# Group norm, stencil and 1x1 convolution on one core: the work on PSUM moved from VectorE to ScalarE, the pixel sums to TensorE

## The chip, the cores and the metric

The kernel runs on one core of a Trainium2 chip. The metric is the device time of one execution in microseconds (us); lower is better. A profile of one execution shows the core's engines: TensorE (PE in the rows, its weight loads PEld), VectorE (DVE), ScalarE (ACT), GpSimd (POOL), SyncE (SP), and a queue of 16 DMA engines that SP, and after the change ScalarE too, feed.

## What is computed

The reference, cut to what matters (x is 16 x 192 x 128 x 128, float32):

```
def layer(x, w, b):                       # w: 192 x 192, b: 192
    n = group_norm(x, groups=32, eps=1e-5)      # over 6 channels x 128 x 128
    lap = [[0,-1,0],[-1,4,-1],[0,-1,0]]         # per channel, zero padding
    out = n + depthwise_conv(n, lap)            # = 5 * here - four neighbours
    return x + conv1x1(out, w) + b
```

The kernel folds the norm into the rest: the stencil runs on raw x with a border that holds the group's mean, the 1x1 weights are multiplied by each channel's 1/deviation (`rstd`), and mean times weights goes into the bias.

## The kernel before

An image is split into its top and bottom half of 64 rows. Channels 0 to 127 of either half are stream 0 and 1 ("A"), channels 128 to 191 of both halves lie together on 128 partitions as stream 2 ("B", its bottom half on partitions 64 to 127). A **step** is 16 rows of the three streams, four steps an image; a **block** is 8 rows (128 x 3 x 1024 elements), eight blocks an image, numbered 0 to 7; a **tile** is half a block (512 columns). `ring` holds six steps, so loads run two steps and more ahead. Stores go out per block from the place in `ring` where the input stood.

All order is written out by hand, engine by engine, and held together by semaphores. For each block:

- VectorE: `neighbours_inside` (up + left into `q`, L468), `neighbour_sum` (`q` + shifted `q` into `z`, L481), `stencil` (5 * x - z, L490), and for the block before it `evacuate` (L500: PSUM `m1` + bias + x into `ring`, A's result). Each of the first three is two instructions, A and B.
- GpSimd: `neighbours_edges` writes the first and last column of `q` (L284, L285); VectorE's `neighbour_sum` waits for it.
- ScalarE: `carry` (last row of `q` to the first, L375), `evacuate` of B's two tiles (L383, PSUM `m2` + bias), and, between them, the sums of the next image: Square and Identity over 2048 elements a time with an accumulator (L328, 24 an image).
- TensorE: `mix_to_a` (L592 to L595) and `mix_to_b` (L607 to L610), fp32. L594 and L595 use 64 rows each, L609 and L610 64 columns each. L608 multiplies x by the identity, which adds x to B's result. A matmul runs as two passes, so the page counts it twice.

At the **seam** between two images (block 6 and 7 of the one) the sums become group means (`group_averages` on TensorE, L566 to L571), `mean`, border rows and deviation (ScalarE, GpSimd, VectorE), and the scaled weights of the next image, which must stand before its block 0 is multiplied. All loads and stores are issued by SP.

Of the kernel before, what the change touches and what calls it, by code (L numbers as in the profile page):

```python
# [15 lines left out]
GROUPS = 32  # L16
# [5 lines left out]

# [8 lines left out]
ROWS = SLOT_ROWS + 2  # L31
# [10 lines left out]
QW = W + 1  # L42

# [3 lines left out]

# [3 lines left out]
PREP = 6  # L51

def conv_preact_kernel(nc: bass.Bass, x, w_lhst, bias_cols, group_avg, identity, out):
    x_flat = x.rearrange("b c h w -> b c (h w)")
    out_flat = out.rearrange("b c h w -> b c (h w)")
# [3 lines left out]
    with ExitStack() as ctx:  # L60
# [6 lines left out]
        def sem(name):  # L67
# [3 lines left out]
        q = sb("q", [P, STREAMS, SUB_ROWS + 1, QW])  # L71
        z = sb("z", [P, 2, STREAMS, SUB])

        unused = sb("unused", [P, SLOT_ROWS * W], U8)
        w_raw = sb("w_raw", [P, WTS])
        wts = sb("wts", [P, WTS])
        gavg = sb("gavg", [P, GAVG])
        ident = sb("ident", [P, P])

        pairs = sb("pairs", [P, 13, 2])  # L80
        (mean_square, square_mean, var, var_floor, var_eps, std, rstd0, rstd_sq, newton, newton_scaled, newton_factor,
         rstd, mean_rstd) = (pairs[:, n, :] for n in range(13))
        bias_raw = sb("bias_raw", [P, 2])
        bias = sb("bias", [P, 2])
        partials = sb("partials", [P, 2, STREAMS, STEPS])
        sums = sb("sums", [P, 2, 2])
        mean = sb("mean", [P, STREAMS])
        constants = sb("constants", [P, 3, 2])
        eps, minus_half, three_halves = (constants[:, n, :] for n in range(3))
# [8 lines left out]
        constants_ready = sem("constants_ready")  # L98
        loaded = [sem(f"loaded{k}") for k in range(STEPS)]
        first_loaded = [sem(f"first_loaded{t}") for t in range(2)]  # L100
        stored = sem("stored")
        partial_ready = sem("partial_ready")
        sums_ready = sem("sums_ready")
# [3 lines left out]
        prep_step = sem("prep_step")  # L107
        var_ready = sem("var_ready")
        var_floor_ready = sem("var_floor_ready")
        std_ready = sem("std_ready")  # L110
        rstd0_ready = sem("rstd0_ready")
        rstd_ready = sem("rstd_ready")
        mean_rstd_ready = sem("mean_rstd_ready")
        first_sums_ready = sem("first_sums_ready")
        q_inside_a_ready = sem("q_inside_a_ready")
        q_inside_b_ready = sem("q_inside_b_ready")
# [3 lines left out]
        weights_to_a_ready = sem("weights_to_a_ready")  # L120
        weights_to_b_ready = sem("weights_to_b_ready")
        bias_sums_ready = sem("bias_sums_ready")
        bias_ready = sem("bias_ready")
        q_edges_ready = sem("q_edges_ready")
        s_ready = sem("s_ready")
        s_a_ready = sem("s_a_ready")
        z_ready = sem("z_ready")
        m1_ready = sem("m1_ready")
        m2_ready = [sem(f"m2_ready{h}") for h in range(2)]
        m1_evacuated = sem("m1_evacuated")  # L130
        m2_evacuated = [sem(f"m2_evacuated{h}") for h in range(2)]

        def load_count(k):
            return 16 * (4 if k in (0, STEPS - 1) else 3)

        def landed(img, k):

            return load_count(k) * (img + 1) - (32 if k == STEPS - 1 else 0)  # L140

        STATS = 2 * STREAMS * STEPS

        CARRIES = SUBS - 1

        def slot(img, k, turn=0):

            base = ((img * STEPS + (k + turn)) % RING) * SLOT
            return ring[:, bass.ds(base, SLOT)].rearrange("p (t r c) -> p t r c", t=STREAMS, r=ROWS)

        def rows(img, s, first, count):

            r = 1 + (s * SUB_ROWS) % SLOT_ROWS + first
            return slot(img, s * SUB_ROWS // SLOT_ROWS)[:, :, r:r + count, :]

        def wait_past(engine, semaphore, count):

            if not isinstance(count, int) or count > 0:
                engine.wait_ge(semaphore, count)
# [3 lines left out]

        @block.sync
        def _(sp):
            def load(img, k):

                dst = slot(img, k)
                r0 = k * SLOT_ROWS - 1
                bot0 = 0 if k == 0 else 1  # L170
                bot1 = ROWS - 1 if k == STEPS - 1 else ROWS
                if 0 < k < STEPS - 1:
                    sp.dma_start(dst[:, 0:2, 1:ROWS, :].rearrange("p t r c -> p t (r c)"),
                                 x_half[img, 0:CA, :, (r0 + 1) * W:(r0 + ROWS) * W]).then_inc(loaded[k], 16)
                else:
                    own = isinstance(img, int) and img == 0 and k == STEPS - 1
                    top_loaded, bottom_loaded = first_loaded if own else (loaded[k], loaded[k])
                    sp.dma_start(dst[:, 0, 1:ROWS, :].rearrange("p r c -> p (r c)"),
                                 x_flat[img, 0:CA, (r0 + 1) * W:(r0 + ROWS) * W]).then_inc(top_loaded, 16)
                    sp.dma_start(dst[:, 1, bot0:bot1, :].rearrange("p r c -> p (r c)"),  # L180
                                 x_flat[img, 0:CA, (HALF + r0 + bot0) * W:(HALF + r0 + bot1) * W]
                                 ).then_inc(bottom_loaded, 16)
                sp.dma_start(dst[0:CB, 2, 1:ROWS, :].rearrange("p r c -> p (r c)"),
                             x_flat[img, CA:C, (r0 + 1) * W:(r0 + ROWS) * W]).then_inc(loaded[k], 16)
                sp.dma_start(dst[CB:P, 2, bot0:bot1, :].rearrange("p r c -> p (r c)"),
                             x_flat[img, CA:C, (HALF + r0 + bot0) * W:(HALF + r0 + bot1) * W]
                             ).then_inc(loaded[k], 16)

            def store(img, s, k=None):

                sp.wait_ge(m1_evacuated, img * SUBS + s + 1)
                src = rows(img, s, 0, SUB_ROWS)
                a, b = s * SUB, (s + 1) * SUB
                sp.dma_start(out_half[img, 0:CA, :, a:b],
                             src[:, 0:2, :, :].rearrange("p t r c -> p t (r c)")).then_inc(stored, 16)
                if k is not None:

                    before = k + RING - STEPS
                    sp.wait_ge(loaded[before % STEPS], landed(img + before // STEPS, before % STEPS))  # L200
                sp.wait_ge(m2_evacuated[1], img * SUBS + s + 1)
                sp.dma_start(out_half[img, CA:C, 0, a:b],
                             src[0:CB, 2, :, :].rearrange("p r c -> p (r c)")).then_inc(stored, 16)
                sp.dma_start(out_half[img, CA:C, 1, a:b],
                             src[CB:P, 2, :, :].rearrange("p r c -> p (r c)")).then_inc(stored, 16)

            def image(img, loads):
                for k in range(STEPS):
                    subs = SUBS // STEPS
                    for s in range(k * subs, (k + 1) * subs):  # L210
                        store(img, s, k if k in loads and s % subs == 0 else None)
                    if k in loads:

                        sp.wait_ge(stored, 48 * (img * SUBS + (k + 1) * subs))
                        ahead = k + RING
                        load(img + ahead // STEPS, ahead % STEPS)

            for t in range(RING):
                if t >= STEPS:

                    sp.wait_ge(loaded[t % STEPS], landed(0, t % STEPS))
                load(t // STEPS, t % STEPS)
                if t == 0:
                    sp.dma_start(w_raw[:, :], w_lhst).then_inc(consts_loaded, 16)
                    sp.dma_start(gavg[:, :], group_avg).then_inc(consts_loaded, 16)
                    sp.dma_start(ident[:, :], identity).then_inc(consts_loaded, 16)
                    sp.dma_start(bias_raw[:, :], bias_cols).then_inc(consts_loaded, 16)
            image(0, range(STEPS))
            with sp.Fori(1, B - 2) as img:
                image(img, range(STEPS))  # L230
            image(B - 2, range(RING - STEPS))
            image(B - 1, ())

            sp.wait_ge(stored, 48 * B * SUBS)

        @block.gpsimd
        def _(pool):
            def variance(img):
                pool.wait_ge(mean_square_ready, img + 1)  # L240
                pool.tensor_tensor(square_mean, mean[:, 1:3], mean[:, 1:3], ALU.mult).then_inc(prep_step, 1)
                pool.wait_ge(prep_step, img * PREP + 1)
                pool.tensor_tensor(var, mean_square, square_mean, ALU.subtract).then_inc(var_ready, 1)

            def reciprocal_std(img):

# [46 lines left out]
            def image(img, last=False):  # L293
                for s in range(1, SUBS):
                    neighbours_edges(img, s)
                if not last:
                    prepare(img + 1)
# [378 lines left out]
```

## Time and profile before

| | |
|---|---|
| device time, median of 3 runs | 1667.95 us (1667.69 to 1669.01) |
| span of the profiled execution, first to last instruction | 1665.4 us |
| busy: TensorE, VectorE, ScalarE, GpSimd | 93%, 96%, 60%, 23% of the span |
| HBM traffic | 415.7 MB, 250 GB/s over the span |

The profiled execution has no time of its own beside its span; the median of the runs is 2.55 us above that span. Times in rows count from the span's start. An engine's busy time says how long instructions ran on it, not whether anyone waited for them; what ends a wait is shown in brackets at the end of a row of the timeline.

### The profile page before, as it was taken

The page shows a single profiled execution, that of the slowest core. Times are in us where ns is not written, and L with a number is a line of the kernel's source. Part 1 is how long each engine was busy: PE and PEld are TensorE (multiplying, and loading weights), DVE is VectorE, ACT ScalarE, POOL GpSimd, SP SyncE.
Part 4 walks back from the last instruction along what each step waited for, and adds up shares of the span by engine and source line. Part 5 has one row for each costly group of instructions (what it writes and reads, how often), then busy time and mean ns, then how long its engine had stood idle before and what let it go on. Part 6 is the DMA issues. An engine that isn't in the chain of part 4 may idle for free.

```text
span 1665.4 us, 16993 instructions
## 1 busy us (share of the span) xinstructions
PE 1556.7 (93%) x4448; PEld 508.2 (31%) x4448; DVE 1600.0 (96%) x966; ACT 1001.4 (60%) x1322; POOL 387.4 (23%) x423
## 2 busy tenths in 40 slices
PE   0499999999999999999999999999999999999998
PEld 0133323333333333333333333333333333333322
DVE  5799999999999999999999999999999999999996
ACT  4476674748657476674747657475674648667311
POOL 0303114232221312114231221322114230231320
PEclk9999999999999999999999999999999999999999
DMA  9667778878777777868868777777878868777334
GB/s 315 206 222 259 265 241 274 273 236 274 260 250 273 261 256 255 272 238 274 274 236 275 258 253 272 258 261 252 269 243 273 273 238 275 255 262 267 127 114 151
DMA packets 84046, 415.93 MB, mean 250 GB/s; under 512 B 9920, under 2 KB 10304, under 8 KB 59456
## 3 DMA queue, kind: packets, MB, share of 16 engines
q1 hardware_dynamic: 84032, 415.77, 74.5%
q8 instruction: 6, 0.10, 0.0%
q14 instruction: 8, 0.07, 0.0%
HBM read 214.40 MB, written 201.33 MB: 250 GB/s over the span
## 4 chain that ended last, share of the span: by engine, by line
PE 40%; DVE 31%; issue 19%; ACT 5%; DMA 2%; DVEq 1%; SPq 1%; POOL 1%; ACTq 0%; POOLq 0%
DVE z L481 10%; DVE q L468 7%; PE m L607 7%; DVE ring L500 7%; PE m L609 7%; PE m L592 6%; PE m L594 6%; DVE z L490 6%; PE m L608 6%; PE m L593 5%; ACT unused L328 3%; DMA ring<-x_dram 2%; ACT q L375 1%; DVEq L468 1%; PE small L578 0%
## 5 line engine op out<-in xcount | busy, mean ns | idle before, releaser
L328 ACT ACTIVATE unused<-ring 128x2048 uint8 (+1 forms) x372 | 708.6, 1905 | 67.5 <-DMA ring<-x_dram 46.5
L481 DVE TENSOR_TENSOR z<-q 128x2048 f32<-128x2048 f32 (+1 forms) x256 | 437.5, 1749 | 27.3 <-POOL q L285 27.0
L490 DVE SCALAR_TENSOR_TENSOR z<-ring,z 128x2048 f32<-128x2048 f32 (+1 forms) x256 | 437.2, 1747 | 0.0
L468 DVE TENSOR_TENSOR q<-ring 128x2032 f32 (+3 forms) x256 | 433.9, 1735 | 0.0
L284 POOL TENSOR_TENSOR q<-ring,mean 128x24 f32<-128x24 f32 (+1 forms) x128 | 192.4, 1503 | 950.2 <-ACT q L375 945.3
L383 ACT ACTIVATE ring<-m,bias 128x512 f32 (+1 forms) x256 | 173.9, 683 | 252.5 <-PE m L610 252.1
L592 PE MATMUL m<-z,wts 128*128 128x512 f32 x512 | 287.3, 643 | 22.9 <-DVE ring L500 22.5
L500 DVE SCALAR_TENSOR_TENSOR ring<-m,bias,ring 128x2048 f32 (+1 forms) x128 | 299.7, 2341 | 8.9 <-PE m L595 8.9
L607 PE MATMUL m<-z,wts 128*128 128x512 f32 x512 | 290.0, 648 | 0.0
L594 PE MATMUL m<-z,wts 64*128 64x512 f32 x512 | 287.6, 641 | 0.0
L595 PE MATMUL m<-z,wts 64*128 64x512 f32 x512 | 287.5, 641 | 0.0
L609 PE MATMUL m<-z,wts 128*64 128x512 f32 x512 | 276.7, 622 | 0.0
L610 PE MATMUL m<-z,wts 128*64 128x512 f32 x512 | 276.7, 622 | 0.0
L608 PE MATMUL m<-ring,ident 128*128 (+1 forms) x512 | 265.7, 601 | 0.0
L593 PE MATMUL m<-z,wts 128*128 128x512 f32 x512 | 262.3, 594 | 0.0
L592 PEld LDWEIGHTS m<-z,wts 128*128 128x128 f32 x512 | 76.3, 188 | 215.4 <-issue 215.2
L375 ACT ACTIVATE q<-q 128x387 f32<-128x387 f32 x112 | 58.2, 520 | 133.6 <-DVE z L481 133.6
L608 PEld LDWEIGHTS m<-ring,ident 128*128 128x128 f32 x512 | 98.2, 192 | 123.8 <-issue 123.8
L593 PEld LDWEIGHTS m<-z,wts 128*128 128x128 f32 x512 | 97.6, 191 | 123.0 <-issue 123.0
L594 PEld LDWEIGHTS m<-z,wts 64*128 64x128 f32 x512 | 75.6, 185 | 194.9 <-issue 194.9
L607 PEld LDWEIGHTS m<-z,wts 128*128 128x128 f32 x512 | 76.2, 188 | 189.0 <-issue 188.7
L283 POOL TENSOR_TENSOR q<-ring 128x381 f32 (+1 forms) x16 | 59.5, 3719 | 267.9 <-ACT ring L344 201.9
(63 smaller groups left out, 590.2 us busy)
## 6 DMA issues: line engine op xcount, KB each, us to landing
out_dram<-ring SPq DMA_DIRECT2D x128, 1024.0 KB, 4.6
ring<-x_dram SPq DMA_DIRECT2D x32, 2176.0 KB, 8.6
out_dram<-ring SPq DMA_DIRECT2D x256, 256.0 KB, 4.8
ring<-x_dram SPq DMA_DIRECT2D x96, 544.0 KB, 10.3
ring<-x_dram SPq DMA_DIRECT2D x32, 1088.0 KB, 5.0
ring<-x_dram SPq DMA_DIRECT2D x16, 1152.0 KB, 7.8
ring<-x_dram SPq DMA_DIRECT2D x16, 1024.0 KB, 7.4
ring<-x_dram SPq DMA_DIRECT2D x16, 576.0 KB, 11.5
```

The costliest lines, as they stand in the source:

```text
L328: act.activation(unused[:, :], slot(img, k, RING * kind)[:, t, 1:1 + SLOT_ROWS, :].rearrange("p r c -> p (r c)"), ACT.Square if kind else ...
L468: dve.tensor_tensor(q[:, t, 1:SUB_ROWS + 1, 1:W], x9[:, t, 0:SUB_ROWS, 1:W], x9[:, t, 1:SUB_ROWS + 1, 0:W - 1], ALU.add).then_inc(ready, 1)
L481: dve.tensor_tensor(zs[:, t, :, :], q[:, t, 0:SUB_ROWS, 0:W], q[:, t, 1:SUB_ROWS + 1, 1:QW], ALU.add).then_inc(ready, 1)
L490: op = dve.scalar_tensor_tensor(out=zs, in0=here[:, t, :], scalar=5.0, in1=zs, op0=ALU.mult, op1=ALU.subtract)
L500: dve.scalar_tensor_tensor(out=dst, in0=m1[:, :, :, :].rearrange("p t h c -> p t (h c)"), scalar=bias[:, 0:1], in1=dst, op0=ALU.add, op1=A ...
L592: pe.matmul(m1[:, 0, h, :], w_aa, zt[:, 0, :], start=True, stop=False)
L593: pe.matmul(m1[:, 1, h, :], w_aa, zt[:, 1, :], start=True, stop=False)
L594: pe.matmul(m1[:, 0, h, :], w_ba[0:CB, :], zt[0:CB, 2, :], start=False, stop=True)
L595: mm = pe.matmul(m1[:, 1, h, :], w_ba[CB:P, :], zt[CB:P, 2, :], start=False, stop=True)
L607: pe.matmul(m2[:, h, :], w_bb, zt[:, 2, :], start=True, stop=False)
L608: pe.matmul(m2[:, h, :], ident[:, :], xt, start=False, stop=False)
L609: pe.matmul(m2[0:CB, h, :], w_ab, zt[:, 0, :], start=False, stop=True)
```

## The change

VectorE keeps the three stencil instructions and the small arithmetic of the norm. GpSimd keeps the edge columns (one instruction a block). ScalarE now copies x into PSUM ahead of the matmuls (`seed`), adds the bias as it moves A's and B's results out (`evacuate`), and squares; the plain sums are made by TensorE (`sum_pixels`: a 0/1 matrix of 32 columns, four strips of 512 pixels into four groups of 32 PSUM partitions), reduced once an image by VectorE. The identity matmul L608 is gone, since every sum starts from the seeded x. PSUM `m` has two halves, one for each tile of a block; the weights are held twice. Loads and stores of B's bottom half are issued by ScalarE. The rows above an image's bottom half come from a small load of their own (`top_row`). Loops over images are written out in full instead of a counted loop. The diff is cut and put together by engine:

```diff
-        m1 = pb("m1", [P, 2, 2, TILE])
-        m2 = pb("m2", [P, 2, TILE])
+        m = pb("m", [P, 2, STREAMS, TILE])
+        pixel_sums = pb("pixel_sums", [P, TILE])
 # ScalarE
-                act.activation(dst, m2[:, h, :], ACT.Identity, bias=bias[:, 1:2]).then_inc(m2_evacuated[h], 1)
+            def squares(n, k, part):      # part 0: A, 4096 elements; part 1: B, 2048
+                act.activation(unused[...], planes, ACT.Square, accum_out=partials[:, part, k:k + 1])
+            def seed(n, s, h):
+                wait_past(act, evacuated[h], n * SUBS + s)
+                act.activation(m[:, h, :, :], tile_rows(n, s, h), ACT.Identity).then_inc(seeded[h], 1)
+            def evacuate(n, s, h):
+                act.wait_ge(summed[h], n * SUBS + s + 1)
+                act.activation(here[:, 0:2, :], m[:, h, 0:2, :], ACT.Identity, bias=bias[:, n % 2, 0:1])
+                act.activation(here[:, 2, :], m[:, h, 2, :], ACT.Identity, bias=bias[:, n % 2, 1:2])
+            squared_at = ((0,), (1,), (2,), (3,), (), (4,), (5, 6, 7), ())
+                for s in range(SUBS):
+                    if more and s == SUBS - 1:
+                        means_and_pads(n + 1); bottom_pads(n + 1); deviation(n + 1)
+                    evacuate(n, s, 0)
+                    carry(*following)          # not ahead of a block 7
+                    seed(*following, 0)
+                    next_squares(n, s)
+                    if s == SUBS - 1: scale_weights(n + 1)
+                    evacuate(n, s, 1)
+                    seed(*following, 1)
+                    store_bottom(n, s)         # in even blocks a load of B's bottom half first
 # VectorE, for block s of image n
-                        neighbours_inside(img, s + 1); neighbour_sum(img, s + 1); stencil(img, s + 1)
-                        evacuate(img, s)
+                        neighbours(n, s + 1); neighbour_sum(n, s + 1); stencil(n, s + 1)
+                        if s == SUBS - 2 and n + 1 < B:
+                            sum_runs(n + 1); sum_squares(n + 1)
+                    elif n + 1 < B:            # s == 7
+                        neighbours(n + 1, 0); variance(n + 1); top_neighbours(n + 1)
+                        neighbour_sum(n + 1, 0); reciprocal_deviation(n + 1); stencil(n + 1, 0)
 # TensorE
+            pixels_at = ((0,), (1,), (), (), (), (2,), (3,), ())
+            set_bits()                         # six full matmuls, once, before the first seed
+                    whole(n, g, 0); half_rows(n, g, 0); half_columns(n, g, 0)     # .then_inc(summed[0], 1)
+                    half_columns(n, g, 1); half_rows(n, g, 1); whole(n, g, 1)     # .then_inc(summed[1], 1)
+                    for k in pixels_at[s]: sum_pixels(n + 1, k)                   # 12 matmuls of 32 columns
+                    if s == SUBS - 2: group_averages(n + 1)
```

TensorE's queue for one tile, before: A's four matmuls of tile 1, then B's four of tile 0 (`ident` is the identity, 64x512 an output of 64 partitions).

```order
L592 MATMUL m<-z,wts 128x512
L593 MATMUL m<-z,wts 128x512
L594 MATMUL m<-z,wts 128x512
L595 MATMUL m<-z,wts 128x512
L607 MATMUL m<-z,wts 128x512
L608 MATMUL m<-ring,ident 128x512
L609 MATMUL m<-z,wts 64x512
L610 MATMUL m<-z,wts 64x512
```

TensorE's queue of the changed kernel, from tile 1 of block 6 over the seam to the start of block 7.

```order
L551 MATMUL m<-z,wts 128x512 x2
L552 MATMUL m<-z,wts 128x512
L508 MATMUL pixel_sums<-ring,gof 32x512 x12
L518 MATMUL small<-run_sums,gmean 128x1 x2
L525 MATMUL small<-square_sums,gavg 64x1
L526 MATMUL small<-square_sums,gavg 64x1
L528 MATMUL small<-square_sums,gavg 64x1
L529 MATMUL small<-square_sums,gavg 128x1
L531 MATMUL small<-square_sums,gavg 64x1
L533 MATMUL small<-square_sums,gavg 64x1
L551 MATMUL m<-z,wts 128x512 x2
L552 MATMUL m<-z,wts 128x512
```

The identity matmuls left the tiles; twelve matmuls of 32 columns came in behind blocks 0, 1, 5 and 6, and behind block 6 the queue now waits for two results, `run_sums` and `square_sums`.

ScalarE's queue of the changed kernel in block 6 (evictions L323 and L324, seeds L316, squares L277).

```order
L323 ACTIVATE ring<-m,bias 128x2x512
L324 ACTIVATE ring<-m,bias 128x512
L316 ACTIVATE m<-ring 128x1536
L277 ACTIVATE unused,partials<-ring 128x2048
L277 ACTIVATE unused,partials<-ring 128x4096
L277 ACTIVATE unused,partials<-ring 128x2048
L323 ACTIVATE ring<-m,bias 128x2x512
L324 ACTIVATE ring<-m,bias 128x512
L316 ACTIVATE m<-ring 128x1536
L255 DMA ring<-x_dram 64x2176
L265 DMA out_dram<-ring 64x1024
L283 ACTIVATE mean<-small 128x1
```

Three squares of the next image stand between the two evictions of block 6, and a load and a store are issued between the last seed and the means; before, no DMA stood in this queue.

VectorE's queue of the changed kernel at the seam, from the stencil of block 7 to that of the next image's block 0.

```order
L454 SCALAR_TENSOR_TENSOR z<-ring,z 128x1024
L384 TENSOR_REDUCE run_sums<-pixel_sums 128x1
L380 TENSOR_REDUCE square_sums<-partials 128x2
L424 TENSOR_TENSOR q<-ring 128x2x8x127
L424 TENSOR_TENSOR q<-ring 128x8x127
L388 SCALAR_TENSOR_TENSOR pairs<-mean 128x2
L392 TENSOR_TENSOR pairs<-mean_square,pairs 128x2
L394 TENSOR_SCALAR pairs<-pairs 128x2
L430 TENSOR_TENSOR q<-top_row,ring 128x3x127
L441 TENSOR_TENSOR z<-q 128x2048
L444 TENSOR_TENSOR z<-q 128x1024
L398 RECIPROCAL pairs<-pairs 128x2
```

The eviction L500 left this queue; the two reductions wait for TensorE's pixel sums and ScalarE's last square, and the neighbours of the next image stand behind them.

## Rows read from the trace of the kernel before

**Rows 1.** The page's part 1: busy time, share of the span, instructions.
```profile
PE 1556.7 (93%) x4448; PEld 508.2 (31%) x4448; DVE 1600.0 (96%) x966; ACT 1001.4 (60%) x1322; POOL 387.4 (23%) x423
```
**Rows 2.** Timeline, VectorE, one block, and one image later: start us, us, engine, line.
```profile
838.02 3.39 DVE L468 TENSOR_TENSOR q<-ring 128x2032 f32 x2
841.33 3.42 DVE L481 TENSOR_TENSOR z<-q 128x2048 f32<-128x2048 f32 x2
844.66 3.42 DVE L490 SCALAR_TENSOR_TENSOR z<-ring,z 128x2048 f32<-128x2048 f32 x2
848.00 0.16 DVE L432 TENSOR_REDUCE sums<-partials 128x2 f32<-128x16 f32 x1
...
947.77 0.16 DVE L432 TENSOR_REDUCE sums<-partials 128x2 f32<-128x16 f32 x1
```
**Rows 3.** Timeline, TensorE, the same block.
```profile
838.24 1.10 PE L592 MATMUL m<-z,wts 128*128 128x512 f32 x2 [0.41 <-DVE ring L500]
...
841.19 1.12 PE L592 MATMUL m<-z,wts 128*128 128x512 f32 x2
...
846.08 0.64 PE L609 MATMUL m<-z,wts 128*64 128x512 f32 x1
846.08 0.64 PE L610 MATMUL m<-z,wts 128*64 128x512 f32 x1
```
**Rows 4.** Groups by line and shape, ScalarE: count, busy us, mean ns, idle before.
```profile
L328 ACT ACTIVATE unused<-ring 128x2048 uint8 x336 | 640.0, 1905 | 58.2 <-DMA ring<-x_dram 38.3 <-ACT unused L328 7.9
...
L383 ACT ACTIVATE ring<-m,bias 128x512 f32 x224 | 152.1, 683 | 184.5 <-PE m L610 184.1
...
L375 ACT ACTIVATE q<-q 128x387 f32<-128x387 f32 x112 | 58.2, 520 | 133.6 <-DVE z L481 133.6
```
**Rows 5.** Timeline, ScalarE: one eviction and two accumulating sums.
```profile
842.14 0.67 ACT L383 ACTIVATE ring<-m,bias 128x512 f32 x1
842.71 1.90 ACT L328 ACTIVATE unused<-ring 128x2048 uint8 x1
...
844.83 1.91 ACT L328 ACTIVATE unused<-ring 128x2048 uint8 x1
```
**Rows 6.** Timeline, GpSimd and VectorE, one block's edge columns.
```profile
920.83 2.64 POOL L284 TENSOR_TENSOR q<-ring,mean 128x24 f32<-128x24 f32 x1 [9.41 <-ACT q L375]
...
923.28 2.34 DVE L500 SCALAR_TENSOR_TENSOR ring<-m,bias,ring 128x2048 f32 x1
```
**Rows 7.** Timeline, GpSimd and VectorE at a seam.
```profile
854.80 0.25 POOL L285 TENSOR_TENSOR q<-ring,mean 128x27 f32<-128x27 f32 x1
855.24 3.43 DVE L481 TENSOR_TENSOR z<-q 128x2048 f32<-128x2048 f32 x2 [1.45 <-POOL q L285]
```
**Rows 8.** Windows behind two seams: busy us by engine, then TensorE's clock, DMA share.
```profile
448.80:453.80 5.00, 4.61 (x18) 1.93 (x20) 5.00 (x6) 1.14 (x6) 2.12 (x1) 0.71 0.94 359
...
748.30:753.30 5.00, 4.79 (x23) 2.22 (x24) 5.00 (x6) 0.98 (x5) 2.30 (x1) 1.00 0.94 371
```
**Rows 9.** Timeline, TensorE, the first of those seams.
```profile
449.19 0.22 PE L566 MATMUL small<-sums,gavg 128*64 128x2 f32 x1 [1.13 <-DVE sums L434]
...
450.05 1.23 PE L607 MATMUL m<-z,wts 128*128 128x512 f32 x2
...
454.62 1.12 PE L592 MATMUL m<-z,wts 128*128 128x512 f32 x2
```
**Rows 10.** Timeline of SP's queue, and the page's DMA issues to landing.
```profile
827.18 0.53 SPq L202 DMA_DIRECT2D out_dram<-ring  x1
...
ring<-x_dram SPq DMA_DIRECT2D x96, 544.0 KB, 10.3
```
**Rows 11.** Timelines: start and end of the span.
```profile
15.56 1.28 ACT L328 ACT_TABLE_LOAD   x1 [15.56 <-DMA bias_raw<-bias_cols_dram]
...
67.85 2.07 PE L592 MATMUL m<-z,wts 128*128 128x512 f32 x2
...
1661.79 0.60 SPq L204 DMA_DIRECT2D out_dram<-ring  x1
```

More of the change, by code:

```diff
@@ L42 @@
 QW = W + 1
+QROWS = SUB_ROWS + 1
 WTS_A, WTS_BA, WTS_BB = C, CA, P
@@ L204, in store @@
[L204 to L216, printed above, removed]
+                sp.dma_start(out_half[n, CA:C, 0, a:b],
+                             src[0:CB, 2, :, :].rearrange("p r c -> p (r c)")).then_inc(stored, 16)
@@ L227, in _ @@
                     sp.dma_start(bias_raw[:, :], bias_cols).then_inc(consts_loaded, 16)
[L228 to L234, printed above, removed]
+            for n in range(B):
+                for s in range(SUBS):
+                    store(n, s)
+                    if s == 0 and n + 1 < B:
+                        sp.wait_ge(top_loaded, 32 * (n + 1))
+                        load_top(n + 1)
+                    ahead = n * STEPS + s // 2 + RING
+                    if s % 2 == 1 and ahead < B * STEPS:
+                        sp.wait_ge(stored, 32 * (n * SUBS + s + 1))
+                        an, ak = divmod(ahead, STEPS)
+                        sp.wait_ge(loaded[ak], landed(an - 1, ak))
+                        load(an, ak)
@@ L284, in neighbours_edges @@
-                pool.tensor_tensor(q[:, :, first:SUB_ROWS + 1, 0], up[:, :, :, 0], m, ALU.add)
-                pool.tensor_tensor(q[:, :, first:SUB_ROWS + 1, W], here[:, :, :, W - 1], m,
-                                   ALU.add).then_inc(q_edges_ready, 1)
-            def prepare(img):
-                neighbours_edges(img, 0)
-                variance(img)
-                reciprocal_std(img)
[L293 to L297, printed above, removed]
@@ new lines, in _, with next_squares @@
+            squared_at = ((0,), (1,), (2,), (3,), (), (4,), (5, 6, 7), ())
+            def next_squares(n, s):
+                for unit in squared_at[s]:
+                    squares(n + 1, unit // 2, unit % 2)
+            for t in range(STEPS):
+                load_bottom(t)
+            act.wait_ge(zeros_ready, 1)
+            act.wait_ge(bits_set, 1)
+            for k in range(STEPS):
+                if k >= 2:
+                    load_bottom(STEPS + k - 2)
+                for part in range(2):
+                    squares(0, k, part)
+                if k == 0:
+                    seed(0, 0, 0)
+                    seed(0, 0, 1)
@@ L505, in image @@
+            dve.wait_ge(loaded[1], landed(0, 1))
+            neighbours(0, 0)
+            sum_runs(0)
+            sum_squares(0)
+            variance(0)
+            top_neighbours(0)
+            neighbour_sum(0, 0)
+            reciprocal_deviation(0)
+            stencil(0, 0)
+            dve.wait_ge(consts_loaded, 80)
+            for n in range(B):
                 for s in range(SUBS):
-                    if s < SUBS - 1:
-                        neighbours_inside(img, s + 1)
-                        neighbour_sum(img, s + 1)
+                    if s + 1 < SUBS:
+                        neighbours(n, s + 1)
@@ L537, in _ @@
[L537 to L548 removed]
+                            total_bias(n)
@@ new lines, in sum_pixels @@
+            def sum_pixels(n, k):
+                pe.wait_ge(loaded[k], landed(n, k))
+                if k == 0:
+                    wait_past(pe, run_sums_ready, n)
+                for t in range(STREAMS):
+                    of = gof[:, 0:GROUPS] if t < 2 else gof[:, GROUPS:GSUM]
+                    for run in range(RUNS):
+                        tile = slot(n, k)[:, t, run * TILE_ROWS:(run + 1) * TILE_ROWS, :].rearrange("p r c -> p (r c)")
+                        mm = pe.matmul(pixel_sums[run * GROUPS:(run + 1) * GROUPS, :], of, tile,
+                                       start=k == 0 and t == 0, stop=k == STEPS - 1 and t == STREAMS - 1,
+                                       tile_position=(0, run * GROUPS), skip_group_check=True)
+                if k == STEPS - 1:
+                    mm.then_inc(pixels_summed, 1)
@@ L613, in image @@
+            group_averages(0)
+            for n in range(B):
                 for s in range(SUBS):
+                    g = n * SUBS + s
                     if s == 0:
[L615 to L622 removed]
```

666 lines of the change are left out of this document (325 added, 341 removed).

## The prediction

> **What bounds the kernel now.** I read the page's part 1 first: VectorE is busy 96% of the span and TensorE 93% [rows 1]. Two engines that full say nothing about who waits, so next the timelines of one block. VectorE runs without a gap: 3.31 us for the neighbours, 3.33 for their sum, 3.34 for the stencil (start to start), 9.98 in all, then the eviction of 2.34 [rows 2, 6]; that makes a block of 12.25. TensorE works off eight units (a full matmul, or a pair of half matmuls that start together, as L609 and L610 do to the hundredth) from 838.24 to 846.08, 0.98 us a unit, and its first matmul of the block waits for VectorE's eviction [rows 3]. Twelve units are 11.8 of 12.25: VectorE paces the kernel and TensorE is 4% behind it. An image takes 947.77 - 848.00 = 99.8 us [rows 2], eight blocks and some 1.8 us at the seam, most of it VectorE's 1.45 us wait for GpSimd [rows 7]. So whatever is taken from VectorE is worth little until TensorE loses work too.
>
> **The prices.** VectorE loses L500: 9.98 us a block. But every VectorE instruction that stays reads two operands from SBUF, and GpSimd's edge columns came through only when the eviction, which reads PSUM, began: issued at 920.83, they ended 0.2 us behind L500's start at 923.28 [rows 6]. Without L500 they come through when VectorE has run out of work, as at the seam, where the op takes 0.25 and VectorE starts 0.19 behind its end [rows 7]. I add 0.65 a block (bounds 0, if GpSimd gets in first, and 1.45): 10.6 a block, 85 an image. No longer the bound.
>
> TensorE loses the identity matmul, two units of twelve: 9.8 a block. It gains the pixel sums, 48 matmuls of 32 columns an image. No row shows 32 columns; the nearest is the pair of 64 columns that starts together. I take four abreast as one unit, 12 units an image, 2.94 us behind each of blocks 0, 1, 5, 6 (bounds: 12 units, 24 two at a time, 48 alone). With 2.6 us of small matmuls an image costs 8 x 9.8 + 11.8 + 2.6 = 92.8. Half matmuls now follow each other in four places a block where no row shows the step; 0.1 us either way on each would be 3 us an image either way.
>
> ScalarE: 2048 elements take 1.905 and 387 take 0.520 [rows 4], so 0.834 ns an element: 3.61 for the 4096 of a square of A, 1.48 for a seed of 1536, 1.11 for A's eviction (from the 0.683 of 512). Start to start, a 512 eviction takes 0.57 and a square 2.12 with its accumulator [rows 5], so an evicted tile 1.6, a seed 1.4, the squares 3.82 and 2.11. That is 26 + 22 + 24 an image, with carries and the seam 78: not the bound on average, but ScalarE now stands between a tile's sum and the next block's matmuls. No row shows ScalarE writing PSUM; bounds for a seed are 1.2 and 1.8.
>
> **The walk over one image**, with 0 where ScalarE sees tile 0 of block 6 summed. ScalarE evicts to 1.7, seeds to 3.2, squares 2.11 + 3.82 + 2.11 to 11.2 (including the accumulator), evicts and seeds tile 1 to 14.4. TensorE finishes tile 1 at 4.6 and the pixel sums at 7.5, then waits: VectorE's reduction of them ends at 8.6, that of the squares at 11.4, the averages at 12.3. Block 7 runs from 12.3 to 22.1, the bias sums to 23.2. VectorE, idle until the reductions, makes the neighbours of the next image to 14.7 (the mean stands at 14.6), the variance to 15.4, the top row to 16.0, waits for GpSimd's three ops to 17.0, sums to 20.4, takes 1.1 for five dependent small ops, and ends the stencil at 24.8. So TensorE idles 1.1 + 2.1 at the averages and 1.6 before block 0, which starts at 24.9. Its tile 0 is seen summed at 30.1.
>
> From there TensorE is rarely late for anything. Block 1 starts behind the pixel sums at 37.6 (its stencil stands at 35.5), block 2 at 50.3, block 3 at 60.1. In block 2 ScalarE has 10.7 us of work (two evictions, two seeds, carry, a 3.82 square, and 0.1 for each wait on itself) against 9.8, so tile 1 of block 3 starts 1.25 late. Block 4 starts at 71.2, block 5 at 81.0, tile 0 of block 6 ends at 98.7 and is seen at 99.0. Check: 92.8 of work + 6.1 of waits. A slower clock behind the second gap (below) adds 0.5 on average: **99.5 an image, against 99.8**. What VectorE gives up is spent by TensorE at the seam.
>
> **The two ends.** At the start the squares wait for the six bit-setting matmuls, which wait for the constants. Those landed at 15.6 [rows 11]; ScalarE's four early loads and two more constants make it about 18.5. Six cold matmuls take 2.07 and 1.9 for the first two [rows 11] and 0.98 after, to 26.4; four squares of 5.93 and two seeds to 53; the seam's chain from the last square to the stencil without the neighbours (10.3) and a cold clock: TensorE starts at 64, where before it started at 67.85 [rows 11]. Block 0 is seen summed at 71.5. The last image has no squares and no pixel sums, so VectorE paces it at 10.6. The span: 71.5 + 68.9 (to block 6) + 14 x 99.5 + 30.1 + 7 x 10.63 + 4.9 (tile 1) + 1.7 (eviction) + 4.1 (last stores: before, from the last eviction at 1661.2 to 1665.4, with the last issue at 1661.79 [rows 11]) = 1649. The runs' median lies 2.55 above the profiled span, so **1652 us**, against 1667.95: 1% faster.
>
> **DMA.** The bytes stay. ScalarE issues a store a block and a load every second one, 0.53 each on SP's queue [rows 10]. I cost them at nothing: the queue issues them while the last seed (1.48) runs. If that cover fails it is 0.5 to 1.1 a block. B's bottom load of step 1 is issued at the end of block 0, near 40, and the pixel sums of block 1 want it at 47.4; before, such a load landed 10.3 after its issue, behind 2.7 MB of its own step [rows 10]. Alone I take 5 to 6: just in time.
>
> **The clock.** Before, TensorE streams nothing for about two microseconds at a seam, and in the five us behind it the granted clock was below 1 in 5 of 15 seams, 0.66 to 0.72 [rows 8]. There three units took 454.62 - 450.05 = 4.57 instead of 2.94 [rows 9]: 1.6 us at 1.2 GHz in place of 2.4. VectorE's pace hid it. After, the gap from 7.5 to 12.3 is twice that, and a fall there costs block 7 about 1.6, which is just what TensorE waits before block 0; only the second gap, 22.1 to 24.9, would cost, and I count 5 in 15 of 1.6. The Trainium skill ("TensorE: Matmul & The Clock Gate", HAM oscillation) says that long pauses between matmuls put the engine back to half clock each time. By that rule every gap costs, which is the first rival; the trace agrees only so far that some seams fall and some do not.
>
> **Rivals.** (1) The clock falls at both gaps of every seam and stays low through block 7: 1.1 more for the second gap, 1.6 for the first where the wait no longer covers it. 1652 + 15 x 1.1 = 1668 to 1652 + 15 x 2.7 = 1692. It turns the sign from 1.3 us a seam on. For it: the first gap is longer than any before. Against it: 10 of 15 gaps left the clock alone. (2) The seam is shorter than my chain, or units pack tighter when TensorE doesn't wait for VectorE. With no wait at all, 92.8 an image: 1652 - 14 x 6.7 = 1558; half of it 1605. For it: 0.98 a unit holds weight loads that may hide. Against it: ScalarE's three squares in block 6 are 8 us that nothing shortens. (3) Four strips do not run abreast. Two at a time add 2.94 in blocks 0, 1 and 5 and 0.8 at the seam: 15 x 9.6, to 1796; alone, well over 2000. Against it: the pair of 64 columns. (4) ScalarE pays for its DMA issues where it is late, between the last seed and the means (1.1) and in block 2 (up to 1.1): 15 x 1.1 to 2.2, 1668 to 1685.
>
> **How the numbers follow.** I call 0.2% (3.3 us) what a measurement can tell. The walk as it stands, 1630 to 1675 by the half matmuls' steps and the seed's price: 0.50, of which 0.42 faster, 0.04 the same, 0.04 slower. (1) 0.15, mostly slower (0.12, 0.03 the same). (2) 0.13, faster. (3) 0.08, slower. (4) 0.14, slower but for 0.01. Together faster 0.55, same 0.08, slower 0.37. The range leaves out (3) and the far ends of (2) and of (1) and (4) together: 1590 to 1705.
>
> **What the profile will show.** VectorE near 80% busy with its idle time ended by TensorE, ScalarE and GpSimd; TensorE's ten units at 9.8 in blocks 2 and 4; the twelve 32-column matmuls in about 3 us, four starts together; a gap of 3 us before the averages ended by the sum of squares, and one of 1.6 before block 0; about 99.5 from seam to seam; a start near 64. Wrong if the strips start one by one, if the mean waits for ScalarE's DMA issue, if the clock in block 0 is at its lower level at most seams, or if loads end TensorE's waits.

## The result

The changed kernel takes **1608.1 us** (median of 4 runs, 1607.7 to 1612.1) against 1668.3 for the kernel before beside it: a ratio of 0.965 (95% interval 0.963 to 0.966). That is 60 us gained where 16 were forecast; the sign was right. The profiled execution's span is 1610.2 us.

Part 1 of the page, which answers to [rows 1]:

```profile
PE 1477.6 (92%) x5548; PEld 516.5 (32%) x5548; DVE 1336.3 (83%) x960; ACT 1232.6 (77%) x1298; POOL 175.8 (11%) x165
```

VectorE fell from 96% to 83%; TensorE, hardly less busy than before, now sets the pace. Its timeline over a block without pixel sums and without a wait (block 4), beside [rows 3]; one of each pair that starts together is shown:

```profile
891.95 1.88 PE L551 MATMUL m<-z,wts 128*128 128x512 f32 x4
893.66 1.02 PE L552 MATMUL m<-z,wts 128*128 128x512 f32 x2
894.62 0.69 PE L559 MATMUL m<-z,wts 64*128 64x512 f32 x1
895.15 0.59 PE L559 MATMUL m<-z,wts 64*128 64x512 f32 x1
895.68 0.64 PE L567 MATMUL m<-z,wts 128*64 128x512 f32 x1
896.16 0.59 PE L567 MATMUL m<-z,wts 128*64 128x512 f32 x1
896.59 0.59 PE L567 MATMUL m<-z,wts 128*64 128x512 f32 x1
897.01 0.59 PE L567 MATMUL m<-z,wts 128*64 128x512 f32 x1
897.54 0.69 PE L559 MATMUL m<-z,wts 64*128 64x512 f32 x1
898.08 0.59 PE L559 MATMUL m<-z,wts 64*128 64x512 f32 x1
898.60 1.98 PE L551 MATMUL m<-z,wts 128*128 128x512 f32 x4
...
901.28 1.88 PE L551 MATMUL m<-z,wts 128*128 128x512 f32 x4
```

The block takes 901.28 - 891.95 = 9.33 us, not 9.8. Read the starts pass by pass (a matmul is two passes): a pass of the same shape follows after 0.43 (896.59, then 897.01). Where the shape changes, 897.01 to 897.54, it is 0.53, and the next one, to 898.08, 0.54. So a change of shape costs about 0.1 twice, 0.20 in all. A change into 64 columns is cheaper: 0.53 ahead of it (895.15 to 895.68), but 0.48 behind (to 896.16), 0.15 in all. Twenty passes of 0.429, three changes of 0.20 and one of 0.15 make 9.33. The block before held 24 passes and **eight** changes (two into 64 columns, six of the others): 11.8, the same 0.98 a unit that I had divided out. Its starts show the prices too, in the stretch of [rows 3]:

```profile
839.18 1.02 PE L593 MATMUL m<-z,wts 128*128 128x512 f32 x2
840.13 0.69 PE L594 MATMUL m<-z,wts 64*128 64x512 f32 x1
...
840.66 0.59 PE L594 MATMUL m<-z,wts 64*128 64x512 f32 x1
```

The two passes of L593 take 0.95 to the next start, 0.43 and 0.52; L594's two take 0.53 each, the second up to L592 at 841.19.

The seam, in the timelines of ScalarE, VectorE and TensorE; 0 of my walk is ScalarE's eviction of tile 0 of block 6, the first row:

```profile
918.38 1.11 ACT L323 ACTIVATE ring<-m,bias 128x1024 f32<-128x1024 f32 x1 [2.10 <-PE m L568]
```
```profile
925.80 0.69 DVE L384 TENSOR_REDUCE run_sums<-pixel_sums 128x1 f32<-128x512 f32 x1 [6.01 <-PE pixel_sums L508]
929.41 0.16 DVE L380 TENSOR_REDUCE square_sums<-partials 128x2 f32<-128x8 f32 x1 [2.91 <-ACT unused L277]
...
934.64 2.29 DVE L441 TENSOR_TENSOR z<-q 128x2048 f32<-128x2048 f32 x1 [0.49 <-POOL q L240]
...
941.04 1.31 DVE L454 SCALAR_TENSOR_TENSOR z<-ring,z 128x1024 f32<-128x1024 f32 x1
```
```profile
922.95 2.78 PE L508 MATMUL pixel_sums<-ring,gof 128*32 128x512 f32 x24
926.55 0.61 PE L518 MATMUL small<-run_sums,gmean 128*128 128x1 f32 x4 [0.81 <-DVE run_sums L384]
929.62 0.22 PE L525 MATMUL small<-square_sums,gavg 128*64 128x1 f32 x1 [2.47 <-DVE square_sums L380]
...
930.58 3.52 PE L551 MATMUL m<-z,wts 128*128 128x512 f32 x4
933.93 1.02 PE L552 MATMUL m<-z,wts 128*128 128x512 f32 x2
...
941.55 0.28 PE L539 MATMUL small<-pairs,w_raw 128*128 128x1 f32 x2
...
942.59 1.13 PE L551 MATMUL m<-z,wts 128*128 128x512 f32 x2
```

The squares end the wait at 11.0 (forecast 11.2), block 7 starts at 12.2 (12.3), block 0 at 24.2 (24.9). This seam is one of the quick ones: over all 15, block 0 starts at 24.9 on the mean, while VectorE's stencil for it ends at 24.0. Block 7's first four passes take 3.35; they took 1.82 at all 15 seams of a run below in which the granted clock was 1.00 there. Windows (busy us by engine, then granted clock) from block 7's start:

```profile
930.60:934.00 3.40, 3.40 (x7) 1.55 (x6) 3.16 (x6) 3.20 (x9) 0.19 (x1) 0.54 0.62 191
934.00:941.50 7.50, 7.50 (x25) 2.46 (x24) 6.87 (x10) 4.68 (x8) 2.55 (x4) 1.00 0.62 204
```

In the first of them the clock stood near its lower level (1.2 GHz), and so it did at all 15 seams: a stretch as long reads 0.50 to 0.58 there, and the same four passes take 3.15 to 3.57 each time.

What TensorE waited for over the span (total us, times, longest) and what VectorE waited for on GpSimd:

```profile
PE small L525 <- DVE square_sums L380: 41.4, 16, 4.4
PE m L496 <- DMA bias_raw<-bias_cols_dram: 24.5, 1, 24.5
PE pixel_sums L508 <- DMA ring<-x_dram: 20.4, 15, 5.4
PE m L567 <- ACT m L316: 13.7, 15, 0.9
```
```profile
DVE z L441 <- POOL q L240: 8.2, 18, 0.5
```

### The profile page after: what moved, and what is told of

It reads as the page before. It is cut to its first block, busy times and chain, and to the rows that moved or that the text cites. A ratio compares the mean times of both kernels' runs of the same rounds, so it can differ in the third digit from the quotient of the medians.

```text
span 1610.2 us, 15070 instructions
## 1 busy us (share of the span) xinstructions
PE 1477.6 (92%) x5548; PEld 516.5 (32%) x5548; DVE 1336.3 (83%) x960; ACT 1232.6 (77%) x1298; POOL 175.8 (11%) x165
## 4 chain that ended last, share of the span: by engine, by line
PE 54%; ACT 27%; DMA 9%; DVE 5%; issue 4%; SPq 0%; ACTq 0%; POOL 0%; DVEq 0%; POOLq 0%
PE m L551 19%; ACT unused L277 15%; PE m L559 10%; PE m L567 9%; PE m L552 8%; DMA ring<-x_dram 8%; PE pixel_sums L508 5%; ACT ring L323 5%; ACT m L316 4%; ACT ring L324 3%; DVE z L441 2%; DMA bias_raw<-bias_cols_dram 1%; DVE q L424 1%; DVE z L444 1%; DVE z L451 1%
## 5 line engine op out<-in xcount | busy, mean ns | idle before, releaser
L323 ACT ACTIVATE ring<-m,bias 128x1024 f32<-128x1024 f32 x256 | 284.3, 1111 | 323.1 <-PE m L568 284.6
L424 DVE TENSOR_TENSOR q<-ring 128x2032 f32<-128x2032 f32 (+1 forms) x256 | 440.3, 1761 | 83.2 <-ACT q L310 48.2
L316 ACT ACTIVATE m<-ring 128x1536 f32<-128x1536 f32 x256 | 372.1, 1454 | 4.5
L277 ACT ACTIVATE unused<-ring 128x4096 uint8<-128x4096 f32 (+1 forms) x128 | 353.1, 2759 | 3.3
L441 DVE TENSOR_TENSOR z<-q 128x2048 f32<-128x2048 f32 x128 | 291.9, 2280 | 8.2 <-POOL q L240 8.2
L451 DVE SCALAR_TENSOR_TENSOR z<-ring,z 128x2048 f32<-128x2048 f32 x128 | 291.9, 2280 | 0.0
L240 POOL TENSOR_TENSOR q<-ring,mean 128x48 f32<-128x48 f32 x128 | 167.3, 1307 | 967.0 <-ACT q L310 814.6
L567 PE MATMUL m<-z,wts 128*64 128x512 f32 x512 | 250.3, 606 | 13.7 <-ACT m L316 13.7
L508 PE MATMUL pixel_sums<-ring,gof 128*32 128x512 f32 x1536 | 179.6, 601 | 20.5 <-DMA ring<-x_dram 20.4
L324 ACT ACTIVATE ring<-m,bias 128x512 f32<-128x512 f32 x256 | 174.6, 682 | 0.0
L454 DVE SCALAR_TENSOR_TENSOR z<-ring,z 128x1024 f32<-128x1024 f32 x128 | 159.4, 1245 | 0.0
L567 PEld LDWEIGHTS m<-z,wts 128*64 128x64 f32 x512 | 58.3, 136 | 188.7 <-issue 161.5
L384 DVE TENSOR_REDUCE run_sums<-pixel_sums 128x1 f32<-128x512 f32 x16 | 11.1, 691 | 107.4 <-PE pixel_sums L508 107.4
```

What stands on the lines that cost most here:

```text
L277: act.activation(unused[:, 0:size].rearrange("p (t f) -> p t f", t=2 - part), planes, ACT.Square, accum_out=partials[:, part, k:k + 1]).th ...
L316: act.activation(m[:, h, :, :], tile_rows(n, s, h), ACT.Identity).then_inc(seeded[h], 1)
L323: act.activation(here[:, 0:2, :], m[:, h, 0:2, :], ACT.Identity, bias=bias[:, n % 2, 0:1])
L424: dve.tensor_tensor(q[:, t, 1:QROWS, 1:W], x9[:, t, 0:SUB_ROWS, 1:W], x9[:, t, 1:QROWS, 0:W - 1], ALU.add).then_inc(ready, 1)
L441: dve.tensor_tensor(zs[:, part_a, :, :], q[:, part_a, 0:SUB_ROWS, 0:W], q[:, part_a, 1:QROWS, 1:QW], ALU.add).then_inc(s_a_ready, 1)
L451: dve.scalar_tensor_tensor(out=z[:, g % 2, part_a, :], in0=here[:, part_a, :], scalar=5.0, in1=z[:, g % 2, part_a, :], op0=ALU.mult, op1=A ...
```

## The experiments

The table gives, for the kernels that bear on an image's time, the mean time (us) from ScalarE's first eviction in one block to that in the next, over images 1 to 13 (from the trace's starts of that line, L323 in the changed kernel). "Forecast" is my walk, whose last two columns are one number. The steps are those of one profiled execution, the times are medians of the runs; a profiled execution lay up to 6 us from its median.

| | time | 0-1 | 1-2 | 2-3 | 3-4 | 4-5 | 5-6 | 6-7 | 7-0 | image |
|---|---|---|---|---|---|---|---|---|---|---|
| forecast | 1652 | 12.7 | 12.7 | 9.8 | 11.1 | 9.8 | 12.8 | 30.1 | | 99.0 |
| changed | 1608.1 | 12.24 | 13.10 | 10.26 | 9.54 | 9.33 | 12.24 | 19.35 | 10.51 | 96.6 |
| 8 changes of shape | 1676.0 | 12.99 | 12.99 | 10.26 | 10.32 | 10.08 | 12.99 | 19.75 | 11.22 | 100.6 |
| 6 changes | 1627.3 | 12.39 | 12.81 | 10.26 | 9.74 | 9.68 | 12.39 | 19.60 | 10.83 | 97.7 |
| squares early | 1696.9 | 12.24 | 12.92 | 9.37 | 16.17 | 11.88 | 13.03 | 15.81 | 10.70 | 102.2 |
| SP issues | 1594.8 | 12.24 | 12.51 | 10.08 | 9.72 | 9.33 | 12.24 | 19.50 | 10.48 | 96.1 |
| squares mild | 1599.0 | 12.24 | 12.39 | 10.25 | 9.55 | 10.25 | 12.46 | 15.40 | 13.22 | 95.8 |
| gap filled | 1602.5 | 12.24 | 12.34 | 10.26 | 9.54 | 9.33 | 12.24 | 17.07 | 12.74 | 95.8 |
| seam | 1556.2 | 12.24 | 12.43 | 10.08 | 9.72 | 10.08 | 12.63 | 15.99 | 10.46 | 93.6 |

**Eight and six changes of shape.** The same matmuls, reordered within a tile:

```diff
-  whole(n, g, 0); half_rows(n, g, 0); half_columns(n, g, 0)
-  half_columns(n, g, 1); half_rows(n, g, 1); whole(n, g, 1)
+  # eight: full, rows, full, columns, full in either tile
+  # six:   whole, half_rows, half_columns in either tile
```

> Same matmuls in another order within each tile: whole, rows, whole, columns, whole, so the shape of the matmul (full, 64 rows, 64 columns) changes 8 times a block as in the kernel before, not 4 times. Theory A (the unit price of 0.98 that I carried over holds the price of the shape changes, some 0.19 us each by the starts of passes in both traces): a block of matmuls grows from 9.33 to 10.1 us, and with 6 to 8 blocks of an image that TensorE paces the time becomes 1608 + 15 x (6 to 8) x 0.76 = 1676 to 1699. Theory B (TensorE's units are cheaper because it no longer waits for VectorE, whatever their order): block of 9.33, 1608 within 4.

> Both tiles in the order whole, rows, columns: 6 changes of shape a block. Theory A: a block of 9.7, 1608 + 15 x (6 to 8) x 0.38 = 1642 to 1654. Theory B: 1608 within 4. The two runs together also give the price of one change as a slope.

Measured 1676.0 (1.005 of before, 1.003 to 1.007) and 1627.3 (0.975, 0.973 to 0.977). The step 4-5, which nothing but TensorE paces, takes 9.33, 9.68 and 10.08 for 4, 6 and 8 changes. That is theory A; theory B gave 1608. The starts of passes give the same: a change into 64 columns takes 0.15 and any other among these shapes 0.20 (medians over the span), and twenty passes of 0.429 with one, two and two of the cheaper changes add up to 9.33, 9.68 and 10.08. The pages count as many matmuls and weight loads in all three kernels (5548 each), so it is the order that costs. Eight changes land at the low end and six below the range (+19, not +34): the longer block hides waits that the changed kernel has (step 2-3 stays 10.26, step 1-2 falls), and between the pixel sums the second order has only one change more (0-1 and 5-6 by 0.15). With the old number of changes the whole change would have been 0.5% slower than before.

**The kernel before with four changes.** The other half of the same question: VectorE as it was, tile 1's half matmuls ahead of its full ones.

```diff
-  m1: full, rows | full, rows      m2: full, columns | full, columns
+  m1: full, rows | rows, full      m2: full, columns | columns, full
```

> The kernel before, with its matmuls in an order of 4 changes of shape a block in place of 8 (tile 1's half matmuls ahead of its full ones), VectorE as it was. Theory A (VectorE paces the kernel before, at 12.25 a block, and TensorE's saving is worth nothing until VectorE loses work): TensorE's 12 units fall from 11.8 to 11.1 and the time stays at 1668 within 5. Theory B (TensorE's units set the time before too, and the cheaper order alone explains the gain): 1668 - 15 x 8 x 0.75 = 1578 at most, anything under 1650 speaks for it.

Measured 1667.1 beside 1667.4: a ratio of 0.9997 (0.9988 to 1.0007), theory A. TensorE's busy time falls from 1557 to 1487 us, and its waits for VectorE's eviction grow. Those waits in this kernel, and in the kernel before:

```profile
PE m L593 <- DVE ring L500: 81.1, 86, 1.0
```
```profile
PE m L592 <- DVE ring L500: 22.5, 56, 0.4
```

So the cheaper order alone is worth nothing, and all the rest of the change, VectorE's relief in it, with the dear order is worth less than nothing (1676); the 60 us need both.

**Squares earlier, twice.** The squares of the next image are spread over the blocks in two other ways.

```diff
-  squared_at = ((0,), (1,), (2,), (3,), (), (4,), (5, 6, 7), ())
+  squared_at = ((0,), (1, 2), (3,), (4,), (5,), (6,), (7,), ())      # early
+  squared_at = ((0,), (1,), (2,), (3,), (4,), (5,), (6, 7), ())      # mild
```

> Squares of the next image spread earlier (1, 2, 1, 1, 1, 1, 1 over blocks 0 to 6 instead of 1, 1, 1, 1, 0, 1, 3), so that block 6 holds one of 2.11 us. Theory A (the seam is a chain that begins with ScalarE's squares in block 6, as my walk has it): the sum of squares stands before the run sums, block 7 starts about 9 us instead of 12.2 behind tile 0 of block 6, block 0 3.2 earlier, 1608 - 15 x 3.2 = 1560. Theory B (another wait of the same length stands behind the squares: GpSimd's border, ScalarE's DMA issues ahead of the means, or loads): 1600 to 1610.

Measured 1696.9 (1.017, 1.015 to 1.019): neither. The seam did shrink, 19.35 to 15.81, but two squares of A now waited for their loads in every image, and with them the eviction behind: step 2's in block 3 for 6.05 us on the mean, step 3's in block 5 for 2.9. ScalarE's waits:

```profile
ACT unused L277 <- DMA ring<-x_dram: 135.1, 32, 8.2
```

> One square of A (3.82) moves from block 5 to block 4, one of B from block 6 to block 5; none ahead of the block in which its load stood in the changed kernel. Theory A (the seam is paced by the squares of block 6, and the run with them earlier was slower only because three squares then waited for loads): the step from block 6 to 7 shrinks from 19.35 to 17.2 us, block 4's square makes block 5 up to 1.1 late as block 2's does block 3, 1576 to 1593. Theory B (squares may not be moved at all without a wait elsewhere of the same size): 1605 or more.

Measured 1599.0 (0.959, 0.957 to 0.960), between the two theories. The step from block 6 to 7 is 3.95 shorter: 2.1 for the square and most of the rest for the clock, which now stays up in block 7 at 10 of 15 seams. The step to block 0 takes 2.71 of it back, and block 4 costs 0.9, where up to 1.1 was foreseen. TensorE at that seam, before block 0, and VectorE's stencil:

```profile
932.24 0.20 PE L543 MATMUL small<-pairs,w_raw 128*64 128x1 f32 x1
933.88 3.19 PE L551 MATMUL m<-z,wts 128*128 128x512 f32 x4 [1.44 <-issue]
```
```profile
932.56 1.21 DVE L454 SCALAR_TENSOR_TENSOR z<-ring,z 128x1024 f32<-128x1024 f32 x1
```

"issue" says that the profile shows no releaser; block 0 starts 0.1 behind the end of L454. The seam has two chains of nearly one length, the squares to block 7 and the mean to block 0's stencil, and shortening one shows the other. The clock takes a share too: at the 10 seams where it stays up in block 7, it falls behind the wait for the stencil instead (0.50 to 0.69 over the first 5 us of block 0), and block 0's first tile is seen summed 6.5 to 7.9 us after its start, not 5.0.

**The gap filled.**

```diff
+  for _ in range(5):                       # ahead of group_averages, in block 6
+      pe.matmul(small[:, 8:8 + GAVG], gavg[:, 0:P], gavg[:, :], start=True, stop=True)
```

> Adds five matmuls of gavg on itself (384 columns, two passes, some 3.2 us) into unused columns between the pixel sums of block 6 and the averages, so that TensorE does not pause there. Theory A (the clock that falls at the seam costs block 7 1.5 us, but block 0 could start only 0.2 earlier, since its stencil ends at 942.35 in the profile and block 0 starts at 942.59): granted clock back to 0.99, time 1603 to 1608. Theory B (the slow clock counts in full): 1608 - 15 x 1.5 = 1585.

Measured 1602.5 (0.961, 0.959 to 0.963), clock 0.983 over the span (0.965 in the changed kernel). Timeline and window of one seam with the filler (L539 there), where L557 is the full matmul:

```profile
917.89 3.49 PE L539 MATMUL small<-gavg 128*128 128x384 f32 x10
...
922.71 1.98 PE L557 MATMUL m<-z,wts 128*128 128x512 f32 x4
```
```profile
922.70:932.00 9.30, 9.30 (x32) 3.40 (x29) 8.44 (x14) 7.17 (x14) 1.10 (x4) 1.00 0.90 291
```

Block 7 is 2.28 sooner, and the step to block 0 is 2.23 longer: at the end of the seam nothing is gained, as theory A has it, and the time is 0.5 below its range. The reason is only half of theory A's. Over 15 seams, block 0 of the changed kernel starts 0.96 behind its stencil on the mean (0.2 at the seam from which I took it); here it starts 0.10 behind at every seam, and 0.7 sooner. But TensorE now waits 1.2 to 2.3 us for that stencil, and at 7 of 15 seams the clock falls there. Window of such a block 0, five us from its start:

```profile
838.10:843.10 5.00, 4.97 (x9) 2.01 (x10) 5.00 (x4) 1.37 (x1) 0.00 (x0) 0.66 0.79 252
```

Its first tile is then seen after 6.3 to 6.6 us and not 4.9, which eats the 0.7: the slow clock moved from one block to the next. What the profiled execution gains stands in step 1-2 (13.10 to 12.34), where the load is less late; why it is, no run shows.

**DMA back on SP's queue.** One part of the change is undone.

```diff
+  sp.dma_start(...)      # B's bottom half, loads and stores, behind the others
-  load_bottom(...), store_bottom(...)     # on ScalarE's queue
```

> Undoes one part of the change: B's bottom half is loaded and stored by SP's queue again, no DMA on ScalarE's. Theory A (the move is worth nothing or costs a little: the step-1 load lands 0.8 us late for the pixel sums of block 1, and the issues cost ScalarE 0.1 to 0.3 ahead of the means): 1595 to 1608. Theory B (the move is worth its two issues a block on SP, or brings bytes in sooner): above 1611.

Measured 1594.8 (0.955, 0.954 to 0.957), at the lower end of theory A's range: the move cost 13 us. The seam does not change (19.50 + 10.48 against 19.35 + 10.51), so the issues take no time of ScalarE's that counts, as forecast; step 1-2 loses 0.6 of waiting for loads, and the first eviction comes at 74.1, not 78.9. The constants land 7.7 us earlier; of that 4.8 is left at the first eviction, with a wait of 4.9 for the load of step 3 in between. TensorE's wait for the constants here:

```profile
PE m L494 <- DMA bias_raw<-bias_cols_dram: 16.8, 1, 16.8
```

**The start.** One wait is moved.

```diff
-  act.wait_ge(bits_set, 1)      # ahead of the first squares
+  act.wait_ge(bits_set, 1)      # ahead of the two seeds, now behind the last squares
```

> Only at the start: the first squares no longer wait for the bit-setting matmuls (that wait stands ahead of the two seeds, which move behind the last square). Theory A (the squares are 6 us late only through that wait; then the load of step 3, landed at 49.5, is next): first eviction 4 us earlier, 1603 to 1605. Theory B (loads late throughout, the start is bound by DMA): within 1 us of 1608.

Measured 1613.2 (0.968, 0.966 to 0.969): no gain, and the first eviction at 80.4, 1.4 later. The profiled execution is 1.4 us shorter than the changed kernel's, so the 5 us between the medians stand in no trace. ScalarE then waits for loads instead:

```profile
ACT L277 <- DMA ring<-x_dram: 23.5, 1, 23.5
ACT unused L277 <- DMA ring<-x_dram: 12.7, 3, 7.2
```

**Together, and the seam's second chain.** The first of these joins the mild squares, SP's issues and the start's edit; the second leaves the start's edit out and reorders the seam:

```diff
+  neighbours(n + 1, 0)          # VectorE, block 6: ahead of sum_runs and sum_squares
-  neighbours(n + 1, 0)          # VectorE, block 7
+  means_and_pads(n + 1)         # ScalarE, block 6: ahead of evacuate(n, s, 1)
-  means_and_pads(n + 1)         # ScalarE, block 7
```

> The mild move of the squares, all DMA issued by SP, and the earlier squares at the start, together. If the three gains add up: 1608 - (15 to 31) - 13 - (0 to 4) = 1560 to 1580. If SP's longer list of issues or the loads take back what the squares give: 1590 or more.

> The mild move of the squares and all DMA issued by SP, and the seam's second chain shortened: VectorE makes the next image's neighbours ahead of the two reductions (it idles 7 us there in the run with the mild move), and ScalarE makes the means ahead of the eviction of tile 1 of block 6. Theory A (block 0 waits 1.4 us for VectorE's stencil, which hangs on the means): that wait goes and 28.2 us from block 6 to the next block 0 becomes 26.7, 1587 - 15 x 1.5 = 1565. Theory B (the later eviction and store of block 6 delay block 7's second tile and the loads by as much): 1585 or more.

Measured 1587.1 (0.952, 0.951 to 0.954), 7 above the upper end of what the sum gave, with 12.49 in step 7-0; and **1556.2 (0.933, 0.931 to 0.935)**, the best of all and 9 below theory A, since that step is 10.46 again. Theory A priced the wait alone. Between these two runs block 0 starts 0.7 us sooner on the mean, and its first tile takes 4.96 instead of 6.06: without the wait the clock stays up in every block 0, where it had fallen at 10 of 15 seams. Window of a block 0 in the last run, five us from its start:

```profile
903.30:908.30 5.00, 5.00 (x19) 1.84 (x18) 5.00 (x5) 2.35 (x4) 0.00 (x0) 1.00 0.61 230
```

Which of its two moves does how much was not tried apart.

## Why the prediction was right in sign and short in size

The forecast's own sum against the profile: first eviction 71.5 and measured 78.9 (+7.4); to block 6 68.9 and 65.9 (-3.0); fourteen images 1393.0 and 1352.9 (-40.1); the last seam 30.1 and 29.8 (-0.3); the last seven blocks 74.4 and 69.4 (-5.0); tile 1 and the end 10.7 and 13.3 (+2.6). Together 1610 for 1649. The median lies 2.1 below the profiled span and not 2.55 above it, another -4.6, because the profiled execution was the slowest of the four runs.

- **The step that failed is the unit price**, 0.98 us carried from the old block to the new. The mechanism (ten units, TensorE paces) was right; the price held eight changes of shape, and the new order has four. I had named the place ("four places a block where no row shows the step; 0.1 us either way on each would be 3 us an image either way") and took the middle. A block measured 9.33 where I had 9.8. That is 0.47 a block, in steps 0-1, 4-5 and 5-6 nearly as it stands, and 2.8 over the six steps that TensorE paces. The clock's 0.5 that was not due in block 0 makes 3.3, the seam's 0.2 and 0.2 less of a late tile 3.7, and late loads take 0.9 back: 2.8 of the 2.9 an image that were measured, fourteen times. The stretch of [rows 3] held it: pass by pass its starts are 0.43 and 0.53 apart too. The Trainium skill ("TensorEngine Tiling (Array Packing)", Key Properties) says that a change of tiling mode drains TensorE. The traces agree so far that every change among these shapes costs 0.15 or 0.20 us; that a drain is what takes this time, no run shows.
- **VectorE paced the kernel before** and relief is worth something only with a lighter TensorE: right, from both sides (1667.1 and 1676.0).
- **Pixel sums**, four strips abreast: right; 12.24 less 9.33 is 2.91 a step for 2.94. That the price fits is luck: it is six passes of 0.43 and 0.34 for two changes of shape, not three units of 0.98. Rival 3 fell with it.
- **Rival 2** came near the time (1605 for its half), but not by what it names: with eight changes of shape TensorE waits for VectorE no more and a block still takes 10.08, so units do not pack tighter for want of that wait, and the seam was not shorter.
- **The walk over the seam**: right to a microsecond at each stage, with luck at its end. The stencil stands 0.8 sooner than in the walk, and the slow clock holds block 0 some 0.9 behind it, so that 24.9 came out as forecast. TensorE does not wait before block 0, since block 7 runs slower, and with no second gap the clock stays at 1.00 there. But it fell at the first gap of 15 of 15 seams, where I counted 5 in 15 for the second alone. Rival 1 was right on the first gap. It was wrong on the second and on a clock that stays low through block 7 (1.00 from 934.00 on in the seam above), and so on its price: some 0.9 a seam in place of 1.1 to 2.7.
- **GpSimd's lock on VectorE**, 0.65 a block: wrong. In the last image, which VectorE paces, a block takes 10.1, 0.1 above VectorE's own 9.98; that is most of the -5.0 of the last seven blocks. L240 takes 1.3 us on the mean, but its result stands before VectorE asks for it, but for 8.2 us of waits in all.
- **ScalarE's DMA issues** at nothing: right for ScalarE's own time (rival 4 fell), but the move costs 13 us by way of the loads. **The load of step 1 "just in time"**: late, 13.10 in step 1-2 where 12.24 would do.
- **The late tile in block 3**: 0.9 for 1.25 (L567 waits for the seed 15 times).
- **The start**: the constants landed at 24.5, not 18.5, behind ScalarE's four early loads; that is 6.0 of the 7.4. With SP's queue alone they land at 16.8, and 4.8 us are won, since the loads stand right behind. The load of step 0 is as late: ScalarE's first square, where it waits for nothing else, starts at 23.5 with the four early loads and at 14.9 where SP issues all.

What stays open: what TensorE does in the 0.15 to 0.20 us of a change of shape; why the constants and the first load wait so long beside four early loads; and of the 13 us that the moved issues cost, 4.8 are the first eviction and 14 x 0.46 = 6.4 the images, while the last 2 stand in no trace: the two profiled spans differ by 11.3.

## What to carry to other kernels

Price a matmul by its neighbours, not by the mean of its block: read start to start of passes, count the changes of shape in the old order and in the new. Relief of the engine that paces pays only as far as the next one is lighter, and orders that make that one lighter pay only after the relief. When a seam holds two chains of one length, shorten both, and look where a load stands before work is moved ahead. When a gap in TensorE's work is closed, read the granted clock behind the next gap too: a gain at the one can be lost at the other.

## What was not expected of the hardware

A change of shape costs 0.20 us into full or 64-row matmuls and 0.15 into 64-column ones. The last pass before it is 0.09 to 0.10 longer whichever shapes meet; the first pass behind it is longer by 0.10 where the weights have 128 columns, 0.05 with 64, and 0.02 with the 32 of the pixel sums. A gap at the seam with only small matmuls in it brought the granted clock to 0.50 to 0.58 at every seam; 3.5 us of filler, which computes nothing, held it at 1.00 in block 7. GpSimd's edge columns took 0.3 us beside an idle VectorE and 4.5 us beside a busy one, and still delayed VectorE by only 0.2 (by 0.5 at most in these two runs). GpSimd's timeline in the changed kernel's seam, then, and VectorE behind it, in the run with the mild squares:

```profile
934.31 0.29 POOL L240 TENSOR_TENSOR q<-ring,mean 128x48 f32<-128x48 f32 x1
```
```profile
942.75 4.54 POOL L240 TENSOR_TENSOR q<-ring,mean 128x48 f32<-128x48 f32 x1 [12.26 <-ACT q L310]
...
947.33 2.29 DVE L441 TENSOR_TENSOR z<-q 128x2048 f32<-128x2048 f32 x1 [0.19 <-POOL q L240]
```
